# Sliding-window attention and expert FFN: the shared expert reads a transposed h, and four small jobs of the attention change engine or place

### Which function is being tuned?

```python
mod = (silu(c) @ wmod).reshape(2, 6, 1, 256)        # sa, ca, ga, sb, cb, gb
ga, gb = bounded away from zero (|g| >= 0.25, sign kept)
h = layernorm(x) * (1 + ca) + sa                     # x: [2, 2048, 256] f32
x = x + ga * attention(h, Wq, Wk, Wv, Wo)            # 16 heads of 16, causal window of 128
h = layernorm(x) * (1 + cb) + sb
shared = gelu(h @ w1s) * (h @ w2s) @ w3s             # 256 -> 1024 -> 256
e = argmax(h @ Wg)                                   # 8 experts
routed = gelu(h @ W1[e]) * (h @ W2[e]) @ W3[e]
x = x + gb * (shared + routed)
```

### What was edited?

- Each chunk's transposed h from chunk 4 on (`h_t`, now two buffers) is also stored to a new HBM tensor `h_t`. The shared tiles 2 to 15 load it into `g.rows` already transposed; ScalarE and VectorE split it from there. TensorE's `turn_tile` is gone but for the first routed tile (`turn_rows`). The load of tile i waits for the split of tile i-1.
- The division by the row sums (`divide`) goes from VectorE to GpSimd.
- The negated values (`v_minus`) are made by VectorE, at p = 3 for the chunk after, and no longer by ScalarE at p = 1.
- The copy of the logits goes from VectorE to ScalarE.
- ScalarE rounds probabilities k (`pt`, high part) right after the exponentials, ahead of the rest of k-1 and of `xn`.

```diff
+                if c - 3 >= 2 * SUB:
+                    sp.wait_ge(s["h_t_ready"], c - 2)
+                    sp.dma_start(dram["h_t"][:, :, (c - 3) * P:(c - 2) * P].rearrange("k p t -> p k t"),
+                                 h_t[:, (c - 3) % 2]).then_inc(turned_out[(c - 3) % 2], 16)
...
-                at_least(sp, s["tile_h_transposed"], i - 2)
-                sp.dma_start(g.rows[:], dram["h_rows"][i * TILE:(i + 1) * TILE, :].rearrange("(s p) d -> p s d", p=P)
+                    sp.wait_ge(s["h_parts_ready"], SUB * i)
+                sp.dma_start(g.rows[:].rearrange("p s d -> p (s d)").rearrange("p (k t) -> p k t", k=KD),
+                             dram["h_t"][:, :, i * TILE:(i + 1) * TILE].rearrange("k p t -> p k t")
...
         for k, c, p in steps():
             if live(k - 1):
                 select_prev(k - 1)
+            if p in (0, 2) and inside(c, 1):
+                divide(c - 1, p // 2)
...
             if live(k + 1):
                 exps(k + 1)
+            if live(k):
+                nc.scalar.activation(flat(pt[:, k % RING, 0]), pt_ps[:, k % 2], ACT.Copy)
             if live(k - 1) and rest_on_pe(k - 1):
                 nc.scalar.activation(flat(pt[:, (k - 1) % RING, 1]), pt_ps[:, 1], ACT.Copy)
-            if p == 1 and inside(c):
-                nc.scalar.activation(v_minus[:, c % RING], v_win[:, c % KRING], ACT.Copy, scale=-1.0)
...
-            if live(k):
-                nc.scalar.activation(flat(pt[:, k % RING, 0]), pt_ps[:, k % 2], ACT.Copy)
...
+            if p == 3 and inside(c, 3):
+                act.wait_ge(s["logits_done"], c - 2)
+                nc.scalar.activation(g.logits[:, c - 3, :], rows_ps[:, D:D + E], ACT.Copy)
...
-            if p == 3 and inside(c, 3):
-                keep_logits(c)
             if live(k + 2):
                 join(k + 2)
                 row_max(k + 2)
-            if p == 0 and inside(c, 1):
-                divide(c - 1, 0)
+            if k == 0:
+                negate_values(0)
+            if p == 3 and inside(c + 1):
+                negate_values(c + 1)
...
-            if p == 2 and inside(c, 1):
-                divide(c - 1, 1)
...
+            nc.vector.tensor_scalar(v_minus[:, c % RING], v_win[:, c % KRING], -1.0, None, ALU.mult
...
-            if j == TURN and i:
-                turn_tile(i + 1)
+            if j == TURN and i == STEPS - 1:
+                turn_rows()
```

More of the change, by code:

```diff
@@ L564, in attend @@
     h = t.sb("h2", [P, RING, D])
-    h_t = t.sb("h2_t", [P, KD, P])
+    h_t = t.sb("h2_t", [P, 2, KD, P])
     top, chosen_f, held, onehot, in_all = g.top, g.chosen_f, g.held, g.onehot, g.in_all
@@ L571, in attend @@
     h_out = [t.sem(f"h_out{r}") for r in range(RING)]
+    turned_out = [t.sem(f"turned_out{r}") for r in range(2)]
     gates_own, wo_ready, route_own = t.sem("gates_own"), t.sem("wo_ready"), t.sem("route_own")
@@ L580, in attend @@
              "y_step", "y_used", "xs_ready", "x_mid_out", "chosen", "ranked", "low_ready", "parts_ready",
-             "tile_h_transposed", "tile_h_hi", "listed", "bounds_ready")
+             "tile_h_hi", "listed", "bounds_ready")
     s = {n: t.sem("a_" + n) for n in names}
@@ L604, in rests, with turned @@
         return (n + QUADS - 1) // QUADS
+    def turned():
+        return g.rows[:].rearrange("p s d -> p (s d)").rearrange("p (k t) -> p k t", k=KD)
     def live(n):
@@ L661, in sync @@
                 if i == 2:
-                    for r in range(RING):
-                        sp.wait_ge(h_out[r], 16 * ((CHUNKS - 1 - r) // RING + 1))
-                at_least(sp, s["tile_h_transposed"], i - 2)
-                sp.dma_start(g.rows[:], dram["h_rows"][i * TILE:(i + 1) * TILE, :].rearrange("(s p) d -> p s d", p=P)
+                    for r in range(2):
+                        sp.wait_ge(turned_out[r], 16 * (CHUNKS - 2 * SUB) // 2)
+                else:
+                    sp.wait_ge(s["h_parts_ready"], SUB * i)
+                sp.dma_start(g.rows[:].rearrange("p s d -> p (s d)").rearrange("p (k t) -> p k t", k=KD),
+                             dram["h_t"][:, :, i * TILE:(i + 1) * TILE].rearrange("k p t -> p k t")
                              ).then_inc(rows_of_tile, 16)
@@ L669, in sync @@
                 load_weights(sp, g.raw_next, *(dram[n][0] for n in ("W1", "W2", "W3")), g.next_in)
+                for r in range(RING):
+                    sp.wait_ge(h_out[r], 16 * ((CHUNKS - 1 - r) // RING + 1))
+                sp.sem_inc(g.h_rows_ready, 1)
             store_shared(sp, i - 2)
@@ L723, in modulate, with divide @@
             assert order.n == 1
+        def divide(c, half):
+            pool.wait_ge(s["o_used"], 2 * c + half + 1)
+            if half == 0:
+                at_least(pool, s["att_transposed"], c)
+            nc.gpsimd.tensor_tensor(
+                att[:, half], att_raw[:, half], inverse[:, half].unsqueeze(2).broadcast_to([P, PAIRS, HD]),
+                ALU.mult).then_inc(s["att_ready"], 1)
         pool.wait_ge(g.pad_out, 16 * 2)
@@ L771, in scalar @@
                 exps(k + 1)
+            if live(k):
+                act.wait_ge(s["p_transposed"], k + 1)
+                at_least(act, s["pv_done"], k - 2)
+                nc.scalar.activation(flat(pt[:, k % RING, 0]), pt_ps[:, k % 2], ACT.Copy).then_inc(s["hi_done"], 1)
             if live(k - 1) and rest_on_pe(k - 1):
@@ L784, in scalar @@
                                      bias=minus_mean[:], scale=rstd[:]).then_inc(s["xn_ready"], 1)
-            if live(k):
-                act.wait_ge(s["p_transposed"], k + 1)
-                at_least(act, s["pv_done"], k - 2)
-                nc.scalar.activation(flat(pt[:, k % RING, 0]), pt_ps[:, k % 2], ACT.Copy).then_inc(s["hi_done"], 1)
             if k in SPLIT_AT:
@@ L805, in scalar @@
                                          rows_ps[:, 0:D].rearrange("p (k t) -> p k t", k=KD), ACT.Copy)
-                nc.scalar.activation(h_t[:].rearrange("p k t -> p (k t)"), rows_ps[:, 0:D], ACT.Copy
+                if c - 3 >= 2 * SUB + 2:
+                    act.wait_ge(turned_out[(c - 3) % 2], 16 * ((c - 3 - 2 * SUB) // 2))
+                nc.scalar.activation(h_t[:, (c - 3) % 2].rearrange("p k t -> p (k t)"), rows_ps[:, 0:D], ACT.Copy
                                      ).then_inc(s["h_t_ready"], 1)
+            if p == 3 and inside(c, 3):
+                act.wait_ge(s["logits_done"], c - 2)
+                nc.scalar.activation(g.logits[:, c - 3, :], rows_ps[:, D:D + E], ACT.Copy).then_inc(s["logits_used"], 1)
             if p == 3 and inside(c, 1):
@@ L817, in scalar @@
                 if i + 1 < STEPS:
-                    act.wait_ge(s["tile_h_transposed"], i)
+                    act.wait_ge(rows_of_tile, 16 * i)
                 else:
@@ L821, in scalar @@
                 at_least(act, s["gu_done"], KF * i)
-                nc.scalar.activation(g.s_h_hi[:, (i + 1) % 2], h_ps, ACT.Copy).then_inc(s["tile_h_hi"], 1)
+                nc.scalar.activation(g.s_h_hi[:, (i + 1) % 2], turned() if i + 1 < STEPS else h_ps, ACT.Copy
+                                     ).then_inc(s["tile_h_hi"], 1)
             if k in SPLIT_NEXT:
@@ L851, in sum_parts @@
             dve.wait_ge(s["pv_done"], QUADS * c + 2 * half + 2)
+            at_least(dve, s["att_ready"], 2 * c + half - 1)
             o = o_ps[:, 0:PAIRS * VROW].rearrange("p (h c) -> p h c", h=PAIRS)
@@ L855, in sum_parts @@
             nc.vector.reciprocal(inverse[:, half], o[:, :, 3 * HD]).then_inc(s["o_used"], 1)
[L857 to L863, removed]
         def add_to_x(c):
@@ L877, in variance @@
             nc.vector.bn_aggr(mean_var[:], stats[:]).then_inc(s["var_ready"], 1)
-        def keep_logits(c):
-            dve.wait_ge(s["logits_done"], c - 2)
-            nc.vector.tensor_copy(g.logits[:, c - 3, :], rows_ps[:, D:D + E]).then_inc(s["logits_used"], 1)
         def rest_of_h(c):
@@ L887, in rest_of_h @@
             dve.wait_ge(s["h_t_ready"], c - 2)
-            nc.vector.tensor_tensor(g.s_h_lo[:, tile, :, cols], h_t[:], g.s_h_hi[:, tile, :, cols].bitcast(F32),
+            nc.vector.tensor_tensor(g.s_h_lo[:, tile, :, cols], h_t[:, (c - 3) % 2], g.s_h_hi[:, tile, :, cols].bitcast(F32),
                                     ALU.subtract).then_inc(s["h_parts_ready"], 1)
@@ L893, in rest_of_tile @@
             dve.wait_ge(s["tile_h_hi"], i - 1)
-            nc.vector.tensor_tensor(g.s_h_lo[:, i % 2], h_ps, g.s_h_hi[:, i % 2].bitcast(F32),
+            nc.vector.tensor_tensor(g.s_h_lo[:, i % 2], turned() if i < STEPS else h_ps, g.s_h_hi[:, i % 2].bitcast(F32),
                                     ALU.subtract).then_inc(*((s["h_parts_ready"], SUB) if i < STEPS
@@ L1017, in keep_list, with negate_values @@
             nc.vector.tensor_copy(g.ids[:], g.ids_f[:]).then_inc(g.ids_ready, 1)
+        def negate_values(c):
+            dve.wait_ge(v_in[c % KRING], 16 * (c // KRING + 1))
+            at_least(dve, s["pv_done"], QUADS * (c - RING + 1))
```

(17 more changed lines are left out.)

### Where does the old version spend its time?

One profiled execution on the slowest core, in us unless ns is written; L12 is line 12 of the kernel. 1 busy time (PEld: TensorE's weight loads), 2 busy tenths in 40 slices (PEclk: granted clock), 3 DMA queues, 4 the chain that ended last, 5 costly groups with the idle time before them and its releaser, 6 DMA issues.

```text
span 1115.3 us, 29886 instructions
## 1 busy us (share of the span) xinstructions
PE 1036.4 (93%) x10746; PEld 962.4 (86%) x10750; DVE 794.8 (71%) x1802; ACT 618.6 (55%) x1617; POOL 516.0 (46%) x982
## 2 busy tenths in 40 slices
PE   4888798999999998898999999999999999999995
PEld 4887577777777777788999999999999999999995
DVE  5996799999899999557654444447577767667553
ACT  3665588888788888432443333335355644535332
POOL 5664167777777776410010000023455656555442
PEclk9999899999999998899999999999999999999998
DMA  5998745455664550040131001013242344141110
GB/s 161 309 313 290 221 123 151 127 143 138 213 173 137 143 151 19 16 147 20 39 134 39 29 29 39 20 44 116 88 153 84 123 160 157 49 161 44 47 45 28
DMA packets 130016, 128.93 MB, mean 116 GB/s; under 512 B 9456, under 2 KB 119024, under 8 KB 129904
## 3 DMA queue, kind: packets, MB, share of 16 engines
q1 hardware_dynamic: 118240, 89.17, 26.4%
q0 software_dynamic: 11664, 38.28, 9.8%
HBM read 89.66 MB, written 37.75 MB: 114 GB/s over the span
## 4 chain that ended last, share of the span: by engine, by line
PE 53%; DVE 1%; issue 0%; POOL 0%; ACT 0%; POOLq 0%; DVEq 0%; ACTq 0%
PE s_ps L514 11%; PE s_ps L515 11%; PE s_ps L516 11%; PE pt_ps L1548 3%; PE pt_ps L1550 3%; PE pt_ps L1549 3%; PE pt_ps L1223 2%; PE pt_ps L1224 2%; PE pt_ps L1225 2%; PE o_ps L1526 1%; PE o_ps L1263 1%; POOL out_dram L1391 0%; DVE high_is L992 0%; DVE chunk_at L998 0%; DVE gated_y L913 0%
## 5 line engine op out<-in xcount | busy, mean ns | idle before, releaser
L514 PE MATMUL s_ps<-s_h_hi,w_lo 128*128 128x256 f32 x1152 | 324.6, 282 | 1.3 <-issue 1.1
L515 PE MATMUL s_ps<-s_h_lo,w_hi 128*128 128x256 f32 x1152 | 322.7, 280 | 0.0
L516 PE MATMUL s_ps<-s_h_hi,w_hi 128*128 128x256 f32 x1152 | 322.2, 280 | 0.0
L514 PEld LDWEIGHTS s_ps<-s_h_hi,w_lo 128*128 128x128 f32 x1152 | 217.7, 189 | 2.1 <-issue 1.9
L515 PEld LDWEIGHTS s_ps<-s_h_lo,w_hi 128*128 128x128 f32 x1152 | 217.4, 189 | 0.1
L516 PEld LDWEIGHTS s_ps<-s_h_hi,w_hi 128*128 128x128 f32 x1152 | 217.1, 188 | 0.0
L143 POOL TENSOR_TENSOR scrap<-scrap 128x1 f32<-128x1 f32 x130 | 39.3, 309 | 312.4 <-PE o_ps L1263 175.4
L687 POOL TENSOR_SCALAR_AFFINE_SELECT pt_prev<-pt 128x1024 f16<-128x1024 f16 x128 | 139.7, 1091 | 84.5 <-DVE pt L846 56.4
L1458 ACT ACTIVATE gelu<-s_ps 128x256 f32<-128x256 f32 x160 | 61.0, 381 | 172.5 <-PE s_ps L516 171.5
L798 ACT ACTIVATE gelu<-s_ps 128x256 f32<-128x256 f32 x128 | 49.2, 384 | 191.2 <-PE s_ps L516 191.2
L745 ACT ACTIVATE probs<-s_ps,neg_max 128x128 f32<-128x128 f32 x512 | 146.5, 380 | 14.2 <-DVE neg_max L841 13.6
(11 more groups left out here) (243 smaller groups left out, 3215.0 us busy)
## 6 DMA issues: line engine op xcount, KB each, us to landing
w_raw_next<-in_W POOLq DMA_DIRECT2D x21, 1024.0 KB
qk_scratch<-qk_hilo SPq DMA_DIRECT2D x16, 1024.0 KB, 4.6
q_stack<-qk_scratch SPq DMA_DIRECT2D x128, 128.0 KB, 2.9
k_stack<-qk_scratch SPq DMA_DIRECT2D x128, 128.0 KB, 3.0
v_scratch<-v_rows SPq DMA_DIRECT2D x16, 400.0 KB, 2.8
v_win<-v_scratch SPq DMA_DIRECT2D x32, 200.0 KB, 3.4
x_res<-in_x SPq DMA_DIRECT2D x16, 256.0 KB, 3.0
h_rows_scratch<-h SPq DMA_DIRECT2D x32, 128.0 KB, 2.9
```

The costliest lines, as they stand in the source:

```text
L514: nc.tensor.matmul(out, l_lo, r_hi, start=(i == 0), stop=False)
L515: nc.tensor.matmul(out, l_hi, r_lo, start=False, stop=False)
L516: last = nc.tensor.matmul(out, l_hi, r_hi, start=False, stop=(i == n - 1))
```

### How fast was the old version?

| what | value |
|---|---|
| time, median of 3 runs | 1113.3 us (1111.48 to 1115.41) |
| profiled execution, its own time | 1116.91 us |
| span of the profiled execution | 1115.3 us |
| granted TensorE clock, mean of the span | 0.983 |
| busy: PE, PEld, DVE, ACT, POOL | 1036.4, 962.4, 794.8, 618.6, 516.0 us |
| HBM read, written | 89.66 MB, 37.75 MB |

### What did the forecast say?

The prediction took VectorE to bound the attention, with GpSimd likely to bind next, and TensorE the shared expert. It summed 1113.3 - 13 (attention) - 7 (shared expert) = 1093 us, with 1081 to 1106 us as the range.

### What happened to the run time?

The edit saved 0.88% of the run time.

The changed kernel takes 1103.99 us (median of 5 runs, 1100.46 to 1106.5), against 1113.3 us before, which is a median of 5 runs too. The ratio is 0.9912 with a 95% interval of 0.9895 to 0.9929: 9.3 us faster by the medians.

A forecast was written before the change was run, and what follows sets the result against it.

The forecast's parts named there:

- That VectorE sets the attention's pace, and that taking work from it shortens the chunk: Attention: VectorE, busy for 96.51 of 100 us, sets the pace; it loses 1.15 us of a 10 us chunk.
- The net relief: Attention, VectorE: 1.15 us lost less the negation gained, 0.65 to 0.85 us a chunk, 21 to 27 us over 32 chunks.
- somewhat over half: Attention: the share of the 21 to 27 us net expected to arrive, 13 us, as something else will bind.
- That something else would bind, GpSimd first: Attention: two divisions a chunk take GpSimd from 77.76 to 87 or 93 of 100 us; its masking shares the waits.
- The negation's price: Attention: negating 128x800 bf16 on VectorE, estimated at 0.3 to 0.5 us, bad case 0.9 us, against 0.888 us on ScalarE.
- The attention's 13 us: Attention: saving expected to arrive from the 21 to 27 us net relief of VectorE over 32 chunks.
- The shared expert's 7 us: Shared expert, TensorE busy throughout: 56 of 60 transposes go, at 117 to 140 ns each 6.5 to 8 us.
- That the load of a tile comes early enough and the second store harms nothing: Load issued about one tile ahead should cost the split nothing; one more DMA issue per chunk on SyncE is harmless.
- The side on which it would end: Whole kernel: chance 0.93 for faster by over 0.3%, 0.04 for within 0.3%, 0.03 for slower by over 0.3%.
- strongest way to the other side: Attention: GpSimd's divisions delay masking, negation takes 0.9 us, chunk grows 0.5 us; costs 16 against 7 saved, 1122 us.

The follow-up runs named there:

- attention half alone: Kernel before plus division on GpSimd, negation on VectorE, logits copy on ScalarE and early rounding; shared expert still transposes its tiles: 1109.14 us, ratio 0.9952.
- shared half alone: Kernel before plus only the transposed h store and its load in the shared expert, attention otherwise as before: 1110.26 us, ratio 0.9956.

### Why the kernel became faster, and by half of what was forecast

**The main cause.** The kernel became 9.3 us faster by two halves that add, within their intervals: the attention half alone brought 5.3 us (1109.14 against 1114.44 us), the shared half alone 4.2 us (1110.26), where 13 and 7 us were forecast. In the attention it is the division that left VectorE: with the division alone put back, the changed kernel took 1119.9 us instead of 1104.0, and a chunk 10.26 us instead of 9.58. Part of that is a wait: a division of 0.28 us on VectorE takes 0.77 us there when it starts 0.47 us after GpSimd's mask, and took 0.47 us in the kernel before, 0.76 us after one. The negation's move to VectorE and the earlier rounding are not needed for the gain: with the negation on ScalarE and the rest ahead of the rounding the kernel took 1101.3 us. In the shared expert it is four transposes less a tile on a TensorE that is busy throughout: 16.98 us instead of 17.34.

**That VectorE sets the attention's pace, and that taking work from it shortens the chunk:** right. The net relief was put at 0.65 to 0.85 us a chunk. By the traces VectorE lost 1.15 us a chunk (two divisions of 0.376, the logits' 0.167 and the 0.23 it idled before them) and gained 0.38 for the negation: 0.77 us. The forecast counted on somewhat over half, 13 us in 32 chunks or 0.41 us in each; the steady chunk fell by 0.44 us (10.02 to 9.58). What was missed stands below: how many chunks are steady, and what follows them.

**That something else would bind, GpSimd first:** right in direction. In the trace the chunk is one ring, in which GpSimd holds 3.7 of 9.58 us, the division among them with 0.37 us. What left one engine stands in the ring on another; that this is why 0.77 us of relief gave 0.44 is argued from the chain of waits, and no run isolates it.

**The negation's price, 0.3 to 0.5 us on VectorE, 0.9 as the bad case:** right as a length (0.36 us alone), wrong as an estimate of one number, and that the steady chunks pay the low price is luck: the forecast had no term for the mask. The price depends on whether GpSimd's mask has started: 0.36 us when the negation comes 0.11 us before, 1.23 us when it comes 0.07 us after. With ScalarE's rest put ahead of its rounding, and nothing else changed, the kernel lost 11.3 us that way and took 1115.3 us; with the negation then taken to ScalarE it took 1101.3. The changed kernel has the good order in its steady chunks. In four of its first chunks, where VectorE also splits h, the negation takes 0.73 us, as it starts 0.58 us after the mask, and the chunk 10.65 us against 10.27 before, so these lose 0.38 us each, 1.5 us.

**The attention's 13 us:** this is the first mis-sized term. It assumed the steady saving in all 32 chunks and that all of it would reach the end. The attention half alone had 9.45 us at its last chunk, 6.75 us after the shared expert and 5.3 us by the medians (the two traces themselves lie 6.3 us apart). Of the 31 intervals between the additions to x, 21 had the steady saving of 0.44 us, 9.2 us in all. The first addition came 2.6 us sooner and the next interval saved 0.2 us; four first chunks lost 1.5 us, and the chunk where the second batch begins and the last four, beside which the shared expert starts, lost 1.0 us. That makes the 9.45 us. The passage to the shared expert then gave back 2.7 us. There TensorE waited 1.1 us for a load that starts only after the last logits, which puts the split of the next tile 1.2 us later; and the clock fell to 0.50 in the router's matmuls, which took 1.5 us more (5.89 against 4.36 us from `held_all` to the next product). The router's eight instructions on VectorE before them took 3.7 us, counted from the split of the tile's h, in either kernel.

**The shared expert's 7 us:** the second mis-sized term, measured at 4.2 us. Each transpose was priced at 117 to 140 ns, the mean spacing of the large matmuls and the length of a weight load. A tile fell by 0.37 us for four of them, 0.09 us each; 14 tiles make 5.1 us. And the first tiles gave some back: tiles 1 to 3 together took 66.33 us before and 68.41 in the changed kernel, while tiles 4 to 15 took 205.88 and 201.67. By these two traces the shared expert is 2.1 us shorter, and by the medians of the run with this half alone 4.2 us; the two differ by less than executions of one kernel do (1107.4 to 1114.8 us with this half alone). Where the first tiles lose, the granted clock shows. Stretches of 3 us of the changed kernel (busy PE, PEld, DVE, ACT, POOL, then the clock):

```profile
482.00:485.00 3.00, 0.48 (x3) 0.39 (x4) 2.86 (x8) 0.00 (x0) 0.00 (x0) 0.79 1.00 399
485.00:488.00 3.00, 3.00 (x34) 2.76 (x33) 0.04 (x1) 0.00 (x0) 0.00 (x0) 0.64 1.04 341
...
500.00:503.00 3.00, 1.26 (x6) 1.26 (x7) 2.96 (x7) 0.00 (x0) 0.00 (x0) 0.63 0.00 0
503.00:506.00 3.00, 3.00 (x16) 3.00 (x16) 1.22 (x2) 0.02 (x1) 0.00 (x0) 0.50 0.28 93
506.00:509.00 3.00, 3.00 (x33) 2.90 (x33) 1.89 (x3) 0.67 (x2) 0.00 (x0) 0.73 0.00 0
```

Half clock is 0.50, 1.2 GHz; 1.00 is 2.4 GHz. Before these falls TensorE had waited 3.0 us for the router's `held_all`, and 3.0 us for `gated_y`. Lost clock adds up to (0.21 + 0.36 + 0.37 + 0.50 + 0.27) x 3 = 5.1 us, an upper bound, as TensorE idles in part of it. Before the change only the second fall was there: 0.06, 0.50 and 0.01 of 3 us, 1.7 us, and TensorE had waited 2.1 us for `held_all`. That the wait's added 0.9 us brings the fall isn't shown, for in the kernel with the negation alone back on ScalarE the same wait of 3.0 us stands ahead of the router's matmuls and the clock stays up in them:

```profile
494.00:497.00 3.00, 0.07 (x1) 0.10 (x2) 2.83 (x8) 0.00 (x0) 0.00 (x0) 1.00 1.01 410
497.00:500.00 3.00, 3.00 (x42) 2.97 (x42) 0.45 (x2) 0.00 (x0) 0.00 (x0) 1.00 1.02 341
```

There tiles 1 to 3 took 65.84 us, 2.6 us less than in the changed kernel with the same shared code. From `held_all` to VectorE's next product it took 4.37 us there, as before the change (4.36), and 5.62 us in the changed kernel: 1.3 us of the 2.6 are in the router's matmuls. The second fall is there too, and shorter (1.7 us of lost clock against 3.4). So the falls of the clock are worth about 2.6 us, and what decides whether they come stays open. It isn't the kernel alone: of nine executions of this one, three took 1107.5 to 1108.2 us at a mean granted clock of 0.990, and six took 1111.5 to 1114.4 us at 0.982 to 0.987. The Trainium skill (TensorE: Matmul & The Clock Gate, "What's actually happening") says that the gate follows how busy TensorE has recently been and knows two states; the rows show the two levels, and leave open why two kernels with the same wait differ.

**That the load of a tile comes early enough and the second store harms nothing:** right. With the shared half alone the chunk period stayed at 10.02 us. Only the first load, that of tile 2, was waited for, 0.3 us by ScalarE.

**The side on which it would end:** right. Of the strongest way to the other side, delayed masks and a negation that costs the full 0.9 us, the second part is real: with the rest ahead of the rounding the negation takes 1.23 us, the chunk 10.22 us and the kernel 1115.3 us, no faster than before (1114.4). The changed kernel stays clear of it by a lead of 0.11 us over the mask. The chunk grew by 0.2 us there and not by 0.5.

### What carries over to other kernels?

When work leaves a full engine, look at where it lands: if the new engine stands in a ring of waits with the old one, the relief of the full one is only an upper bound for the chunk's gain; here 0.77 us of relief gave 0.44. A VectorE instruction with all operands in SBUF, laid beside a long GpSimd instruction, can have two prices (the negation did, 0.36 or 1.23 us, and the division, 0.28 or 0.77 us), and which one is paid turns on as little as 0.1 us of phase, so a harmless swap on a third engine can cost more than the change brings; read the instruction's length in the trace, not only its engine's share. Count the steady chunks before multiplying by all of them: here 21 of 31 intervals had the saving. At the seam of two stages look at what else the passage waits for, as part of a saving can be given back there, here 2.7 us.

### What did the runs show of the hardware?

- A VectorE negation of 128x800 bf16 from SBUF to SBUF takes 0.36 us alone. It took 1.23 us when it began 0.07 us after GpSimd's mask of 1.09 us, 0.73 us where it began 0.58 us after it, and when it began 0.11 us ahead, the mask took 1.20 us. Wherever it began during a mask it ended 0.21 or 0.22 us after the mask. ScalarE took 0.888 us for the same negation and stayed between 0.86 and 0.93 us in the four kernels that have it there.
- The division of 128x128 f32 took 0.28 us on VectorE when no mask held it up, 0.47 us when it began 0.76 us after a mask of 1.09 us, and 0.77 us when it began 0.47 us after one: it ended 0.14 or 0.15 us after the mask. On GpSimd it took 0.404 us, a little more than its mean of 0.376 us on VectorE before.
- A TensorE transpose of 128x128 f32 amid matmuls with 256 columns cost 0.09 us of the tile, a third of the 273 ns that its record shows.
- Of four kernels with a 3.0 us wait ahead of the router's matmuls, three showed a fallen clock in them (down to 0.50 to 0.64 over 3 us) and one did not. It also fell after waits of 2.6 us (shared half alone) and of 1.1 and 2.0 us (attention half alone), and not after 2.1 us before the change. From `held_all` to VectorE's next product, over these matmuls, it took 4.36 or 4.37 us with the clock at 1.00, and 5.6 to 7.0 us with the fall.
